# Stacks of the first attention built by identity products on TensorE instead of a trip through DRAM

**Profiler page.** One profiled execution on the slowest core, in us unless ns is written; L12 is line 12 of the kernel. 1 busy time (PEld: TensorE's weight loads), 2 busy tenths in 40 slices (PEclk: granted clock), 3 DMA queues, 4 the chain that ended last, 5 costly groups with the idle time before them and its releaser, 6 DMA issues.

```text
span 274.5 us, 3523 instructions; the slowest of 8 cores (268.2 to 274.5 us)
## 1 busy us (share of the span) xinstructions
PE 195.2 (71%) x1356; PEld 105.6 (38%) x1356; DVE 126.7 (46%) x339; ACT 116.8 (43%) x152; POOL 52.4 (19%) x71
## 2 busy tenths in 40 slices
PE   0549687788848789998447099677407699998755
PEld 0233243666527424443235065234203224443444
DVE  1395279475332687850132546001382097850131
ACT  0389430455731111778245352058333002678341
POOL 8363259200000471110054000031000011110000
PEclk9997979999975999999957759979655989999968
DMA  5357294000861300005000004618000300000000
GB/s 129 102 119 81 34 211 61 3 4 4 211 143 31 57 0 1 4 1 176 8 4 0 0 0 107 66 60 115 0 0 26 62 0 1 1 3 2 2 0 19
DMA packets 10092, 12.69 MB, mean 46 GB/s; under 512 B 3796, under 2 KB 7828, under 8 KB 9732
## 3 DMA queue, kind: packets, MB, share of 16 engines
q1 hardware_dynamic: 6804, 8.86, 15.8%
q0 software_dynamic: 672, 3.02, 5.9%
q10 hardware_dynamic: 2592, 0.52, 1.1%
HBM read 10.03 MB, written 2.26 MB: 45 GB/s over the span
## 4 chain that ended last, share of the span: by engine, by line
PE 46%; DVE 20%; DMA 16%; ACT 10%; issue 5%; SPq 2%; DVEq 0%; ACTq 0%
PE ps L473 9%; PE ps L409 6%; PE ps L364 5%; PE ps L435 4%; DMA stage<-parts_k_a 4%; ACT probs L814 3%; DVE mx L1005 3%; DMA qs<-parts_k_a 3%; DMA qs<-m_rows 3%; SPq L1409 2%; PE ps L586 2%; DMA x_res<-x_all 2%; PE ps L537 2%; DMA qc<-parts_q_c 2%; PE ps L627 2%
## 5 line engine op out<-in xcount | busy, mean ns | idle before, releaser
L814 ACT ACTIVATE probs<-ps 128x1024 f32<-128x1024 f32 (+1 forms) x48 | 45.5, 953 | 62.4 <-PE ps L435 40.3
L364 PE MATMUL ps<-mask_qk,identb 128*128 128x512 bf16 x207 | 58.0, 404 | 3.6 <-issue 3.6
L1005 DVE TENSOR_REDUCE mx<-ps 128x1 f32<-128x512 f32 x64 | 40.7, 683 | 16.4 <-PE ps L409 16.3
L364 PEld LDWEIGHTS ps<-mask_qk,identb 128*128 128x128 bf16 x207 | 21.4, 104 | 25.7 <-issue 8.7
L372 PE MATMUL ps<-wa,xn 128*128 128x128 f32 x12 | 4.1, 444 | 35.9 <-DVE xn L948 27.3
L409 PE MATMUL ps<-ks_c,qc 128*128 128x512 bf16 x64 | 24.3, 400 | 5.9 <-DMA qc<-parts_q_c 2.3
L1021 DVE RECIPROCAL rden<-ps 128x8 f32<-128x8 f32 x20 | 4.1, 206 | 50.6 <-PE ps L537 50.6
L435 PE MATMUL ps<-qc,ks_c 128*128 128x256 bf16 x128 | 19.3, 274 | 0.2
L473 PE MATMUL ps<-probs,v_c 128*32 128x256 f32 x256 | 19.2, 389 | 0.0
L372 PEld LDWEIGHTS ps<-wa,xn 128*128 128x128 f32 x12 | 1.7, 205 | 37.1 <-DVE xn L948 18.9
L339 POOL CAST m_parts<-mx 128x8 bf16<-128x8 f32 x8 | 1.5, 189 | 72.5 <-DVE mx L1005 45.4
(11 more groups left out here) (242 smaller groups left out, 345.9 us busy)
## 6 DMA issues: line engine op xcount, KB each, us to landing
stage<-ctx_all SPq DMA_DIRECT2D x1, 1344.0 KB, 14.1
ks_c<-parts_k_c POOLq DMA_DIRECT2D x4, 256.0 KB, 6.1
stage<-x_all SPq DMA_DIRECT2D x1, 1024.0 KB, 9.5
parts_k_c<-parts_ck POOLq DMA_DIRECT2D x2, 384.0 KB, 3.6
f2w<-w_f SPq DMA_DIRECT2D x1, 576.0 KB, 5.6
f1w<-w_f POOLq DMA_DIRECT2D x1, 512.0 KB, 5.3
ks_c<-parts_k_c POOLq DMA_DIRECT2D x4, 128.0 KB, 8.4
wa<-w_a ACTq DMA_DIRECT2D x1, 384.0 KB, 5.7
```

What stands on the lines that cost most here:

```text
L364: nc.tensor.matmul(bank(b), identb[:, :], mask_qk[:, :, :].rearrange("p a b -> p (a b)"), start=True, stop=True)
L814: nc.scalar.activation(o[:, :, 0:n], slot[:, :, 0:n], ACT.Exp, scale=SCALE, bias=eps_col[:, 2:3] if c.kind == "hyper" else 0.0).then_inc(A ...
L1005: return nc.vector.tensor_reduce(mx[:, f:f + 1], src, AX.X, ALU.max, negate=True)
```

**Timings so far.**

| | before |
|---|---|
| median of 3 runs | 274.35 us (272.7 to 277.48) |
| profiled execution | 276.3 us, span 274.5 us on its slowest core (the others 268.2 to 272.0) |
| busy: TensorE, VectorE, ScalarE, GpSimd | 195.2 (71%), 126.7 (46%), 116.8 (43%), 52.4 (19%) us |
| chain that ended last | TensorE 46%, VectorE 20%, DMA 16%, ScalarE 10%, issue 5% |

**Computes.**

```python
x = x + L0_attn(layernorm(x))          # the first attention: "a0" in the kernel
x = x + L0_xattn(layernorm(x), ctx)    # cross attention: "c0"; c1 is that of the second layer
...
def L0_attn(x):                        # 32 query heads, 8 key and value heads, 8 wide
    qkv = x @ Wqkv
    q, k, v = ...                      # 256, 64 and 64 columns
    aw = softmax(where(causal, q @ k.T / sqrt(8), -inf))
    aw = aw[0::2] - lam * aw[1::2]
    y = (aw @ v) * (1 - lambda_init) @ Wproj
    return transpose(y).reshape(256, 128) @ Wproj
def L0_xattn(x, ctx):                  # ctx: 512 tokens by 96; 16 heads, 8 wide
    q, k, v = x @ Wq + bq, ctx @ Wk + bk, ctx @ Wv + bv
    return softmax(q @ k.T / sqrt(8)) @ v @ Wo + bo
```

**Change tried.** The projection of the first attention now has the tokens on the partitions. ScalarE and VectorE write the three parts, replicated, into `nat` (token, head, 64 slots). TensorE turns `nat` with products against the identity: 20 batches of 512 PSUM columns, which ScalarE (17) and VectorE (3) copy into the stacks in the wanted token order. Six batches run ahead of the first fill, 14 between the fills. The products that kept TensorE busy while the DRAM trip ran (42 ahead of the fills, and one after each early fill) are gone. The values of a0 still go through DRAM, now on SyncE's queue. The splitting of the cross keys and the sum of the cross values with their bias moves from VectorE to GpSimd, which stores and loads the cross keys without waiting for the first attention's stacks. `chk` gets memory of its own and is loaded behind the values, ahead of the loads of maxima on the same queue; three weight loads move to the beginning of that queue.

```diff
+BATCHES = ([("k", 0, 0), ("k", 0, 1)] + [("q", u, i) for u in (0, 1) for i in range(4)]
+           + [("k", 1, 0), ("k", 1, 1)] + [("q", u, i) for u in (2, 3) for i in range(4)])
+    c.early, c.batches = (6, 20) if kind == "causal" else (0, 0)
+    at += [(0.4 + 0.85 * (b - c.early), ("batch", b)) for b in range(c.early, c.batches)]
...
             def project_a0(r=0):
                 for j in range(TILES):
+                    for first, n in ((0, QH * HD), (QH * HD, KVH * HD), (W_A0["v"], 64)):
+                        w = wa0[:, first:first + n]
...
+                        last = nc.tensor.matmul(bank(j)[:, first:first + n], xT[:, j * P:(j + 1) * P], w, start=True, stop=True)
...
+            def batch_pe(b, r):
...
+                    for c in range(8):
+                        last = nc.tensor.matmul(o[:, c * 64:(c + 1) * 64], nat[:, i // 2, 8 * part + c, :],
+                                                identb[:, half:half + 64], start=True, stop=True)
+                last.then_inc(A["tp"], 1)
...
+            def batch_act(b, r):
+                act.wait_ge(att["a0"]["tp"], len(BATCHES) * r + b + 1)
+                nc.scalar.activation(*batch_move(b), ACT.Copy).then_inc(att["a0"]["order_late"], 1)
...
             norm_act("a0")
             xT_act("a0")
+            act.wait_ge(ld["const"], 16 * 3)
+            split_ctx_act(0, "c0")
             split_a0_act()
...
             norm_dve("a0")
+            dve.wait_ge(ld["const"], 16 * 3)
             nc.vector.tensor_copy(mask_kq[:, :], consts[:, 0:P]).then_inc(ini["masks"], 1)
...
+            lambda_sums()
+            split_a0_dve()
...
+            def split_ctx(i, k):                 # on GpSimd: high, rest, middle, low, then values + bias
...
-                other = att["a1" if i else "a0"]
-                pool.wait_ge(other["q_in"], 16 * len(Q_RUNS))
-                pool.wait_ge(other["k_in"], 16 * len(K_RUNS))
+                if i:
+                    pool.wait_ge(att["a1"]["q_in"], 16 * len(Q_RUNS))
+                    pool.wait_ge(att["a1"]["k_in"], 16 * len(K_RUNS))
...
-            stack_a0()
-            max_rows("a0")
-
-            sp.wait_ge(att["a0"]["order"], 3)
-            sp.wait_ge(att["a0"]["order_late"], 3)
+            values_a0()
             sp.dma_start(chk[:, 0:NX]...)
             sp.dma_start(chk[0:DC, NX:]...)
+            max_rows("a0")
             stack_query("c0")
```

More of the change, by code:

```diff
@@ L56 @@
 SAFE_SQUARES = (0.9 * CLAMP / SCALE) ** 2
-WARM = dict(a0=42, c0=8, a1=48, c1=28)
+WARM = dict(c0=8, a1=48, c1=28)
+BATCHES = ([("k", 0, 0), ("k", 0, 1)] + [("q", u, i) for u in (0, 1) for i in range(4)]
+           + [("k", 1, 0), ("k", 1, 1)] + [("q", u, i) for u in (2, 3) for i in range(4)])
+BATCH_BANK = [2, 3, 6, 7, 2, 3] + [b % 4 for b in range(6, 20)]
+BY_ACT = (0, 2, 4)
+BY_DVE = (1, 3, 5)
 W_A0 = dict(qk=0, v=320, ident=384, proj=512, projp=640, end=768)
@@ L235, in build_program @@
         v_nat = sb("v_nat", [P, TILES, 64])
-        parts = dict(a0=sb("parts_a0", [P, 3, NPART, S], BF16), ck=sb("parts_ck", [P, 2, NPART, SC], BF16),
+        parts = dict(ck=sb("parts_ck", [P, 2, NPART, SC], BF16),
                      qk=sb("parts_qk", [P, 2, NPART, S], BF16))
-        rest = dict(a0=sb("rest_a0", [P, 3, S]), ck=sb("rest_ck", [P, 2, SC]), qk=sb("rest_qk", [P, 2, S]))
+        rest = dict(a0=sb("rest_a0", [P, TILES, 320]), ck=sb("rest_ck", [P, 2, SC]), qk=sb("rest_qk", [P, 2, S]))
         clip_sb, sq_sb, x0_sb, f_sb = (probs[:, 4 + i, 0:2 * S].rearrange("p (a n) -> p a n", a=2) for i in range(4))
@@ L271, in build_program @@
         nan_sum, nan_mask = sb("nan_sum", [P, 1]), sb("nan_mask", [P, 1], I32)
[L273 to L275 removed]
+        parts_q = {k: scratch(f"parts_q_{k}", (NPART, P, S), BF16) for k in ("c0", "a1", "c1")}
+        parts_k = {k: scratch(f"parts_k_{k}", (NPART, P, SC if k[0] == "c" else S), BF16) for k in ("c0", "a1", "c1")}
         v_dram = scratch("v_dram", (S, 64), F32)
@@ L292, in build_program @@
         KV = " q_in k_in v_in"
+        BATCH = " tp order order_late"
         ATT_MAX = " s_mm s_max m_split m_tp m_ev row0 row1 row2 row3"
         late_att = sems("late", ATT + ATT_MAX)
-        att = dict(a0=sems("a0", ATT + KV + ATT_MAX + " order order_late o_add"), **{k: late_att | sems(k, KV) for k in ("c0", "a1", "c1")})
+        att = dict(a0=sems("a0", ATT + " v_in" + BATCH + ATT_MAX + " o_add"), **{k: late_att | sems(k, KV) for k in ("c0", "a1", "c1")})
         TAIL = "o_tp o_ev mm mm_ev mm2 add"
@@ L349, in lines, with batch_tile, batch_move, slots @@
             return x.rearrange("p (a n) -> p a n", n=LINE)
[L351 to L355, removed]
+        def batch_tile(b):
+            what, i, _ = BATCHES[b]
+            return i if what == "k" else i // 2
+        def batch_move(b):
+            what, i, part = BATCHES[b]
+            src = bank(BATCH_BANK[b])[0:64, :]
+            if what == "k":
+                dst = ks_a0[0:64, :].rearrange("p (x c t) -> p c x t", c=8, t=16)
+                return dst[:, 4 * part:4 * part + 4, 8 * i:8 * i + 8], src.rearrange("p (c x t) -> p c x t", c=4, t=16)
+            dst = qs[0:64, :].rearrange("p (g c t) -> p c g t", c=32, t=4)
+            return dst[:, 8 * part:8 * part + 8, 16 * i:16 * i + 16], src.rearrange("p (c g t) -> p c g t", c=8, t=4)
+        def slots(j, what, first, step=None):
+            x = nat[:, j, 0:QH, :] if what == "q" else nat[:, j, QH:, :]
+            if step is None:
+                return x[:, :, HD * first:HD * first + HD]
+            return x[:, :, HD * first:HD * (first + 2 * step)].rearrange("p c (s e) -> p c s e", s=2)[:, :, :, 0:HD]
+        def by_chunk(x, what, count=1):
+            x = (x[:, 0:QH * HD] if what == "q" else x[:, QH * HD:(QH + KVH) * HD]).rearrange("p (c d) -> p c d", d=HD)
+            return x if count == 1 else x.unsqueeze(2).broadcast_to([P, QH if what == "q" else KVH, count, HD])
         block = ctx.enter_context(nc.Block())
@@ L376, in project_a0 @@
             def project_a0(r=0):
[L378 to L382, removed]
-                for j in range(TILES):
-                    last = nc.tensor.matmul(bank(3)[:, j * 64:(j + 1) * 64], xT[:, j * P:(j + 1) * P], wa0[:, 320:384],
-                                            start=True, stop=True)
@@ L386, in project_a0 @@
-                last.then_inc(J["v_mm"], 1)
+                for j in range(TILES):
+                    for first, n in ((0, QH * HD), (QH * HD, KVH * HD), (W_A0["v"], 64)):
+                        w = wa0[:, first:first + n]
+                        if first < W_A0["v"]:
+                            w = w.rearrange("p (d c) -> p c d", d=HD)
+                        last = nc.tensor.matmul(bank(j)[:, first:first + n], xT[:, j * P:(j + 1) * P], w, start=True, stop=True)
+                    last.then_inc(split_a0["mm"], 1)
@@ new lines, in batch_pe @@
+            def batch_pe(b, r):
+                J, A = split_a0, att["a0"]
+                what, i, part = BATCHES[b]
+                n = TILES * r + batch_tile(b)
+                pe.wait_ge(J["rep"], 2 * n + (1 if what == "k" else 2))
+                pe.wait_ge(J["l"], 2 * n + (1 if what == "k" else 2))
+                if b in (4, 5):
+                    pe.wait_ge(A["order_late" if b == 4 else "order"], (17 if b == 4 else 3) * r + 1)
+                if b in (8, 9):
+                    pe.wait_ge(J["rep"], 4 * (r + 1))
+                    pe.wait_ge(J["l"], 4 * (r + 1))
+                    pe.wait_ge(J["v_ev"], r + 1)
+                if b >= 10:
+                    pe.wait_ge(A["order_late"], 17 * r + b - 6)
+                o = bank(BATCH_BANK[b])[0:64, :]
+                if what == "k":
+                    for c in range(4):
+                        last = nc.tensor.matmul(o[:, c * P:(c + 1) * P], nat[:, i, QH + 4 * part + c, :], identb[:, :],
+                                                start=True, stop=True)
+                else:
+                    half = (i % 2) * 64
+                    for c in range(8):
+                        last = nc.tensor.matmul(o[:, c * 64:(c + 1) * 64], nat[:, i // 2, 8 * part + c, :],
+                                                identb[:, half:half + 64], start=True, stop=True)
+                last.then_inc(A["tp"], 1)
@@ L481, in attention_pe @@
                 if k == "a0":
+                    for b in range(c.early):
+                        batch_pe(b, r)
                     pe.wait_ge(A["order"], 3 * (r + 1))
+                    pe.wait_ge(A["order_late"], 17 * r + 3)
+                    pe.wait_ge(ini["rows"], 1)
+                    pe.wait_ge(ini["zeros"], 1)
+                    pe.wait_ge(ini["masks"], 2)
+                    pe.wait_ge(split_ck["h"], 2)
                 else:
@@ L489, in attention_pe @@
                         if k == "a0" and i in (6, 12, 18):
-                            pe.wait_ge(A["order_late"], 3 * r + i // 6)
```

(192 more changed lines are left out.)

52 lines of the change are left out of this document (11 added, 41 removed).

**After the run.** Run time went up by 0.95%.

The changed kernel took 276.89 us (median of 12 runs, 275.31 to 279.89), the kernel before 274.43 us on the same chip (12 runs): a ratio of 1.0095, 95% interval 1.0054 to 1.0136, so slightly slower.

A forecast was written before the change was run, and what follows sets the result against it. Transfers were taken to bound the kernel where the change acts. Step 0 would start about 8 us earlier than at 49.5 with later work the same, so 274.4 less 8 gave about 266 us, range 259.5 to 271.5.

The forecast's parts named there:

- The first fill about 12 us earlier: Start of the first attention: without the 17.5 us DRAM trip, the first fill comes near 21 us instead of 33.3.
- The chain of splits and copies on VectorE: Ahead of the first fill: replicated splits and copies on VectorE, estimated at 6.5 us, starting about 13.5 us.
- wait for the constants: Before the VectorE splits and copies: ScalarE first waits for constants landing about 10.5 us, so they start about 13.5.
- Two microseconds lost to the copies among the fills: First fills: fourteen copies of about 0.67 us and their products share the stretch, costing 2 us; unit 0's maxima leave near 32.
- Unit 0's maxima behind the check data, step 0 about 8 us earlier: Queue before step 0: maxima behind 2.4 MB of check data land near 41 or 42; step 0 about 8 us before 49.5.
- From there to the cross attention the work is the same: From step 0 to the cross attention: the work is unchanged, so the 8 us gained at step 0 stay.
- "The chain didn't wait for" the check data and cross keys: From step 0 to the cross attention: check data and cross keys only arrive earlier, which the chain didn't wait for.
- The rival of a long wait that eats the gain (275 us): Before step 0: maxima wait for check loads and cross keys until about 49, TensorE restarts slower, 275 us; no own chance.

**Why the prediction was wrong.**

**The main cause.** The kernel took 276.9 us instead of 274.4 because what the change gained up to the first fill (the first pass over the scores) it lost again within the first attention: 13.2 us gained at the first fill, 13.5 given back before the first attention's end (79.7 us before, 80.0 after). 8.7 of them go to two transfers that the change moved into that stage: with the check data and the cross keys both held until the last load of maxima, the first attention ended at 71.3 us and the kernel ran at 0.977 of the time before. Some 4.3 more go to GpSimd's memsets and weight work, which hold small VectorE operations: with these held back as well it ended at 67.0. The two transfers are about equal, and either one moved alone gave about 5 us (75.1 and 74.9). These stage times come from one profiled execution of each kernel; the mean spans over all executions fall in the same order, 272.1 us for the changed kernel, 267.5 and 266.3 with one of the two held, 264.1 with both.

**The first fill about 12 us earlier: right in size, in part by luck.** It came 13.2 earlier (19.2 against 32.4, means of eight cores). The chain of splits and copies on VectorE took 5.1 us on every core and not the estimated 6.5; on the slowest core it began at 15.0 and not at 13.5, so that the two errors cancel. Nor did it wait for the constants, as was predicted, but for TensorE, which first had the projections of the cross keys and values to do, when their weights had landed at 7.8 us (slowest core, start us, us, what):

```profile
1.67 6.09 DMA w_ctx_sb<-w_ctx
...
7.81 2.07 PE ps L448 x2
9.88 1.71 PE ps L451 x8
...
14.98 0.50 DVE rest_a L1045
```

**Two microseconds lost to the copies among the fills: right.** From first fill to the issue of the first unit's maxima ("unit 0") took 10.3 us after (29.5 less 19.2) and 8.0 before (40.4 less 32.4), means of eight cores.

**Unit 0's maxima behind the check data, step 0 about 8 us earlier: right.** The 12 KB of maxima took 9.5 us to land on the slowest core; step 0, the first product that needs them, came 8.5 us earlier in the mean. With only the check data moved back behind the maxima step 0 came at 35.5 us instead of 38.6. The Trainium skill, "DMA: Bandwidth & Descriptors", section "Queues, rings and completion order", says that each DMA engine takes the descriptors of one queue in the order of its ring; the trace agrees, the 12 KB issued 6 us behind the check data landed at 41.6 us, when those were nearly through (35.8 and 42.3).

**"From there to the cross attention the work is the same": the step that failed.** The prediction let this stage take as long as before, and so put what the moved transfers and GpSimd do in it at nothing. From step 0 to the end of the first attention took 32.6 us before and 41.4 after: 8.8 us more, which eat the 8.5 gained at step 0. The prediction followed the check data to the first load of maxima and stopped. It missed three things.

- The delay travels. The store of the cross keys landed 11.1 us after its issue beside the check data (3.2 to 4.5 with the check data moved away), so that their loads left at 42.4 us, just ahead of the second unit's maxima at 44.4, which then took 8.98 us. In the kernel before those key loads fell on the wait of unit 0, once. With only the check data moved the keys still reach unit 1 by themselves, on four of the eight cores (9.17 us on one of them).
- GpSimd's work lost its hiding place. It had run while all waited for the trip through DRAM and for unit 0's maxima; in the changed kernel it ran among the steps, and small VectorE operations took 7.0 us beyond their usual time, against 1.6 before. The Trainium skill, "SBUF — State Buffer", section "Who interferes with whom", says that VectorE and GpSimd share a pair of ports under an exclusive lock, and that a VectorE instruction with two inputs in SBUF contends with a GpSimd instruction that reads SBUF; the trace agrees, a multiply of 128x8 numbers that takes 0.17 us alone ended at 61.08 us, as the GpSimd operation with two inputs beside it did at 61.06.
- TensorE came out of the waits at a lower granted clock, 0.79 and 0.85 (means of eight cores, 50 to 60 and 60 to 70 us) where it had been 0.96 and 1.00. What that costs by itself no run separates from the waits; it is inside the 8.7 and 4.3.

**"The chain didn't wait for" the check data and cross keys: right, and it should have been a warning.** Loading early what nothing waits for gained nothing here, and it cost 8.7 of the 13.2 us that the change had gained.

**The rival of a long wait that eats the gain (275 us) was near.** It put the whole wait on unit 0, to about 49 us. It was two waits, one for each of two units, and GpSimd's work on top. Holding GpSimd's work back alone didn't help (ratio 1.006), since the waits stayed, the second on six of eight cores; holding back all three gave 12.7 us in the first attention but 0.994 in the time, because that work, itself held 8.8 us by a store beside the check data, then ended too late for the cross attention, which started 25.7 us behind the end of the first instead of 15.

**What to carry to other kernels.**

When a stage gets shorter, list everything that ran in its waits (transfers, another engine's bulk work) and say where each goes now; the old wait may have been its hiding place. Put large loads that nothing waits for behind small ones that the next step needs, on every queue that moves in that stretch and not only on the small load's own: here 12 KB took 9 us, twice, on the slowest core. Follow a delayed transfer one link further, to what it starts and what that in turn collides with.

**What was not expected of the hardware.**

A 128x8 or 128x32 operation on VectorE, 0.17 to 0.2 us alone, took up to 2.17 us on the slowest core beside GpSimd's 2.35 us operations on 128x1024 numbers.

In the run with check data and cross keys held back, three of the eight cores (4, 5 and 6) reached step 0 at 37.1 to 38.6 us and the others at 32.9 to 35.2. The busy times by stretch show the granted clock as the difference; core 0:

```profile
20.00:25.00 5.00, 4.27 (x59) 2.87 (x59) 4.27 (x8) 3.63 (x7) 4.80 (x4) 1.00 0.20 13
...
30.00:35.00 5.00, 4.10 (x39) 2.50 (x39) 4.75 (x7) 2.00 (x3) 4.89 (x3) 1.00 0.02 3
```

and core 5:

```profile
20.00:25.00 5.00, 5.00 (x51) 3.13 (x49) 2.89 (x7) 2.98 (x6) 4.76 (x4) 0.70 0.19 13
...
30.00:35.00 5.00, 5.00 (x58) 3.36 (x58) 3.16 (x6) 2.78 (x6) 4.88 (x3) 0.67 0.01 2
```

At 0.67 to 0.70 of the clock TensorE, and not VectorE, sets the pace of the fills (5.00 us busy of 5), and the same program differs by some 4 us from core to core. As the time is that of the slowest core, these three set it: they end at 265.2 to 268.0 us, the other five at 257.5 to 264.1. Whether the products that the change took out ahead of the fills would have kept the clock up was not tried.
